# A two-stage graph kernel: node-table products in row groups of the array, and preparations moved ahead of softmax and edge pass

## The chip, the cores and the metric

One core of a Trainium2 chip. The metric is the device time of one execution in microseconds (us); the median of several runs counts. The engines are called PE (TensorE), DVE (VectorE), ACT (ScalarE), POOL (GpSimd) and SP (SyncE, whose queue issues most transfers).

## What is computed

`x` has 50,000 nodes of 128 features; 25,000 edges `src -> dst`, sorted by `dst`, have one of four types, the nodes one of three.

```python
h = maximum(layernorm(x), 0)
x = x + HGT(h)
h = maximum(layernorm(x), 0)
x = x + graph_conv(graph_conv(h, W1, b1), W2, b2)

def HGT(h):
    k, q, v = (per node type: h @ W[type] + b[type])
    att = sum_d(q[dst] * (k[src] @ rel_att[r])) * rel_pri[r] / 4      # 8 heads, r the edge's type
    alpha = softmax of att over the edges of one dst
    aggr = segment_sum(alpha * (v[src] @ rel_msg[r]), dst)
    trans = gelu(aggr) @ Wa[type] + ba[type]
    a = sigmoid(skip)[type]
    return layernorm(trans * a + h * (1 - a)) * ln_g[type] + ln_b[type]

def graph_conv(h, W, b):
    return relu(D_in^-0.5 A D_out^-0.5 h W + b)
```

A node without an incoming edge has `aggr = 0`, so its HGT result follows from its own row and three small tables of its type: an added row, a gain and a shift.

## The kernel before

One program with stages one behind the other; within a stage each engine has its own list of instructions, written in order in a step loop, and semaphores tie the lists together. Nothing reorders them.

**Setup** (L258 to L771, to about 272 us) counts degrees, normalizes the nodes into the table `xt`, and builds small tables. `tab9` holds, for each node type, the added row, gain and shift, each split into three bf16 parts that sum to a float: 9 rows, 384 columns (L461). `node_hot` is the matching one-hot table, 9 rows by node. `keep_row` holds for each edge whether it goes on in the segment of the edge before.

**Attention** (L790 to L1266) runs a loop of 208 steps. Step s handles edge tile k (128 edges, both ends) in pieces at fixed delays, and a pair of node tiles u; two steps make one node group of four tiles. Edge side: POOL gathers the two ends of tile s (L891); ACT and PE turn them; SP writes the tile's type flags to memory (L949, `type_row`) and loads them again, spread over all partitions (L944, `mask_in_t`, a ring of RM = 4 buffers); DVE multiplies them in (L1264, `hm`); PE projects (L1101 to L1110) and multiplies by the relation matrices in four 32-row bands (L1165, `rel`); DVE multiplies `rel` by the relation flags (L1217, `kvm`; SP loads the flags `rel_in` every 14 steps, four bands, L956); PE folds the result (L1152), DVE and ACT store scores and messages. Node side: SP loads rows and one-hot columns of group g (`node_load`, L930 `nxr`, L933 `noh`); PE makes the added row `cp` (L1080, at the head of a step) and gain and shift `gb` (L1091, five steps later) from `noh` and `tab9`; DVE adds, takes moments, scales and adds x (L1235 to L1256); POOL adds the second bias (L906) and takes the power -0.5 of the variance (L915, L920, in every second step). `rel`, `cp` and `gb` share four banks of PSUM.

At the head of each step DVE waits for `cp`, `gb` and `rel`:

```python
if on(s):
    dve.wait_ge(c_ready, s + 1)
if on(s - 5):
    dve.wait_ge(gb_ready, s - 4)
...
    dve.wait_ge(rel_ready, k + 1)
```

and at its end, before the mask product L1264, for `hs_ready` and for the load of the mask (`masks_in`). SP's order in a step: mask load, flag store, relation flags, a spill of gathered rows (L963), `node_load` of the next group (even steps), then an output (L971 or L976).

**Softmax** (L1278 to L1397) works on 112 partitions (14 blocks by 8 heads) of 1792 edges with scans along the edges: it loads `keep_row` eight times (four loads on SP, L1303, four on ACT, L1335), makes `reset` from it (L1372), scans for "seen a segment start" (L1373), scans the maximum (L1374), makes `gone` = -keep (L1375); ACT makes `preset` from `seen` (L1339).

**Edge pass** (L1400 to L1682) has 28 groups of seven tiles, in chunks of four and three. `decays(q)` (L1610, q = 0 to 3) makes the decay factors of one 32-row band of blocks on DVE; PE spreads weights and decays (L1555, L1556), DVE scans the messages (L1628, L1634); PE projects with the weights `w_a` (L1575), which DVE scales at the end of the first step (L1679). DVE also clears four one-hot buffers (L1614). Then come the two convolutions (L1689 to L1916), which the change does not touch.

## Time and profile before

| | |
|---|---|
| time, median of 3 runs | 2279.24 us (2278.76 to 2286.26) |
| profiled execution, span | 2490.6 us (the profile gives no other time of its own) |
| PE, DVE, ACT, POOL busy | 1575.9, 1737.1, 1176.9, 1623.9 us (63, 70, 47, 65%) |
| matmuls | 14080 |
| transfers | 325.8 MB, 131 GB/s over the span |

The span is that of one execution under the profiler. A timeline row gives the start in us from the span's start, the duration (of all instructions that the row joins, with their number as x4), the engine (SPq is SP's transfer queue, there the time of issuing), the line, the operation, what is written from what, and in brackets how long the engine sat idle before it and what released it. A matmul's row begins with its start, and its end is modelled; the distance from one row's start to the next tells more of its cost than its duration.

### The profile page before, as it was taken

Reading aid. Unit: us, or ns where it says so; the run is one execution under the profiler, and the core shown is the slowest. Engines: PE = TensorE matmul, PEld = TensorE weight load, DVE = VectorE, ACT = ScalarE, POOL = GpSimd, SP = SyncE. Lnnn points to the kernel's source line nnn. Section 1 sums busy time; section 2 is a strip of 40 time slices with the busy share of each in tenths; the row PEclk is TensorE's granted clock in tenths of the full one; section 3 lists DMA queues with packets and bytes.
Section 4 is the critical chain, followed back from the end, with each engine's and each line's share of the span. In section 5 each row is a group of like instructions: output and inputs, shape, how many; then the busy total and the mean of one; then the engine's idle time right before and its main releaser. Section 6 shows DMA issues by size and latency. Waiting matters only on the chain. (4 is left out here: it accounts for less than half of the span.)

```text
span 2490.6 us, 51072 instructions
## 1 busy us (share of the span) xinstructions
PE 1575.9 (63%) x14080; PEld 1167.3 (47%) x14080; DVE 1737.1 (70%) x5827; ACT 1176.9 (47%) x3585; POOL 1623.9 (65%) x1813
## 2 busy tenths in 40 slices
PE   5810399889999999998719999524445276751100
PEld 1200277777777777777607777323434143430000
DVE  7999588888888888888688999646778266641110
ACT  6910377777777777777525666312333222210000
POOL 0058778878878877888406677566663666667774
PEclk9955699999999999999959999755555555555555
DMA  7469676666666666666414555333333344431110
GB/s 178 110 204 327 178 164 166 160 155 166 165 165 164 166 166 161 165 166 157 111 36 135 167 172 165 90 84 106 103 105 98 73 91 88 93 78 48 42 40 26
DMA packets 422980, 325.80 MB, mean 131 GB/s; under 512 B 70832, under 2 KB 377363, under 8 KB 419733
## 3 DMA queue, kind: packets, MB, share of 16 engines
q1 hardware_dynamic: 386480, 230.75, 34.0%
q0 software_dynamic: 31360, 63.55, 13.3%
q10 hardware_dynamic: 4882, 28.42, 2.9%
q8 instruction: 118, 1.93, 0.3%
q14 instruction: 140, 1.14, 0.2%
HBM read 193.31 MB, written 132.49 MB: 131 GB/s over the span
## 5 line engine op out<-in xcount | busy, mean ns | idle before, releaser
L891 POOL DMA_INDIRECT att_xsd<-xt,ends_i x392 | 421.8, 1076 | 95.5 <-issue 91.7
L1217 DVE TENSOR_TENSOR att_kvm<-att_rel,att_rel_in 128x1024 f32<-128x1024 f32 x196 | 239.9, 1224 | 166.5 <-PE att_rel L1091 142.5
L1891 PE MATMUL conv_pm<-w,conv_sT 128*128 128x128 f32 x392 | 154.7, 498 | 271.0 <-issue 244.7
L1905 DVE TENSOR_TENSOR_SCAN conv_sT<-keep,conv_sT,conv_pT 128x128 f32<-128x128 bf16 x195 | 92.7, 476 | 263.9 <-DMA t<-conv_res 167.8
L1854 POOL DMA_INDIRECT conv_row<-t,idx x196 | 185.8, 948 | 131.3 <-issue 51.1
L1725 POOL DMA_INDIRECT conv_row<-ta,idx x196 | 185.5, 947 | 124.2 <-PE conv_pT L1764 56.2
L1891 PEld LDWEIGHTS conv_pm<-w,conv_sT 128*128 128x128 f32 x392 | 98.6, 312 | 346.4 <-issue 303.3
L1107 PE MATMUL att_proj<-att_hm,w_kv 128*128 128x128 f32 x1568 | 240.4, 276 | 0.0
L1859 POOL DMA_INDIRECT out_dram<-conv_res,out_i x196 | 193.5, 987 | 59.7 <-issue 59.4
L906 POOL TENSOR_TENSOR att_not<-att_nx,rb_all 128x256 f32<-128x256 f32 x196 | 169.6, 865 | 87.9 <-DVE att_nx L1256 52.1
L1107 PEld LDWEIGHTS att_proj<-att_hm,w_kv 128*128 128x128 f32 x1568 | 208.1, 193 | 0.0
L1764 PE MATMUL conv_pT<-ident,conv_row 128*128 128x128 f32 x196 | 82.7, 423 | 176.7 <-issue 81.1
L1010 ACT ACTIVATE att_nhb<-att_nxr 128x128 f32<-128x128 f32 x391 | 168.8, 478 | 32.5 <-DMA att_nxr<-xt 32.5
L1876 ACT ACTIVATE conv_row<-conv_row,ats 128x128 f32<-128x128 f32 x196 | 78.3, 401 | 214.5 <-DMA conv_row<-t,idx 159.6
L1495 POOL TENSOR_TENSOR edge_glm<-edge_gl,edge_mask 128x1536 f32<-128x1536 f32 (+1 forms) x56 | 156.0, 2786 | 26.9 <-ACT edge_gl L1517 20.0
L1020 ACT ACTIVATE att_hh<-att_xsd 128x128 f32<-128x128 f32 x392 | 169.0, 478 | 0.0
L1058 ACT ACTIVATE att_nx<-att_nx,att_nnm,att_nrs 128x128 f32<-128x128 f32 x391 | 168.7, 478 | 0.0
L1165 PEld LDWEIGHTS att_rel<-att_kvs,rel_w 32*128 32x128 f32 x3136 | 109.7, 185 | 123.6 <-issue 88.8
L1165 PE MATMUL att_rel<-att_kvs,rel_w 32*128 32x128 f32 x3136 | 142.9, 295 | 37.0 <-issue 26.3
L1152 PE MATMUL att_km<-att_kvm,att_fold 128*32 128x256 f32 x1568 | 126.8, 387 | 47.9 <-ACT msg_all L1027 25.0
L1105 PE MATMUL att_proj<-att_hs,w_kv 128*128 128x128 f32 x784 | 154.5, 278 | 0.4
L1754 ACT ACTIVATE conv_row<-conv_row,conv_nm,conv_sc 128x128 f32<-128x128 f32 x196 | 80.8, 482 | 156.2 <-DVE conv_nm L1826 113.7
(273 smaller groups left out, 4905.9 us busy)
## 6 DMA issues: line engine op xcount, KB each, us to landing
xt<-xr ACTq DMA_DIRECT2D x23, 1173.0 KB
att_nxr<-xt SPq DMA_DIRECT2D x97, 262.0 KB
att_mask_in_t<-type_row SPq DMA_DIRECT2D x196, 128.0 KB
ta<-att_nx SPq DMA_DIRECT2D x97, 256.0 KB
out_dram<-att_not SPq DMA_DIRECT2D x97, 256.0 KB
xr<-in_x_dram SPq DMA_DIRECT2D x20, 1088.0 KB
xd_rows<-att_xsd SPq DMA_DIRECT2D x196, 65.5 KB
edge_xr<-xd_rows SPq DMA_DIRECT2D x28, 458.5 KB
```

Source lines behind the costliest of these rows:

```text
L891: pool.indirect_dma_start(out=xsd[:, v, k, :], out_offset=None, in_=xt, in_offset=bass.IndirectOffsetOnAxis(ap=ends_i[:, n, k:k + 1], axis ...
L906: pool.tensor_tensor(not_[g % 2][:, js], nx1[g % RB][:, js], rb2_all[:].rearrange("p (o d) -> p o d", o=1).to_broadcast([P, len(tiles_of(u ...
L1010: m = nc.scalar.activation(nhb[:, u % 2, i], nxr[g % RN][:, j, 0:D], ACT.Relu, bias=nxr[g % RN][:, j, C_NA:C_NA + 1], scale=nxr[g % RN][:, ...
L1020: nc.scalar.activation(hh[:, w, e], xsd[:, v, e, 0:D], ACT.Relu, bias=xsd[:, v, e, C_NMR:C_NMR + 1], scale=xsd[:, v, e, C_RSTD:C_RSTD + 1] ...
L1058: m = nc.scalar.activation(nx1[g % RB][:, j], nx1[g % RB][:, j], ACT.Identity, bias=nnm[g % 2][:, j:j + 1], scale=nrs[g % 2][:, j:j + 1])
L1107: nc.tensor.matmul(kvc[:, e], w_kv[:, t, e], hm[:, w, 0, t - 1], start=False, stop=False)
L1165: m = nc.tensor.matmul(relp[:, i, e], rel_e[rows].rearrange("p r f -> p (r f)"), kvs[rows, k % 2, e], start=True, stop=True)
L1217: dve.tensor_tensor(kvm[:, w], relp, rel_in[:, v, BLOCKS[k % RT]:BLOCKS[k % RT] + 1].rearrange("p (o q) e -> p o q e", o=1).to_broadcast([ ...
L1725: pool.indirect_dma_start(out=row[:, n % RW1, :], out_offset=None, in_=ta, in_offset=bass.IndirectOffsetOnAxis(ap=idx[:, 0, n:n + 1], axis ...
L1854: pool.indirect_dma_start(out=row[:, n % RW2, :], out_offset=None, in_=t1, in_offset=bass.IndirectOffsetOnAxis(ap=idx[:, 1, n:n + 1], axis ...
L1859: pool.indirect_dma_start(out=out, out_offset=bass.IndirectOffsetOnAxis(ap=out_i[:, k:k + 1], axis=0), in_=res[:, k, :], in_offset=None, b ...
L1891: nc.tensor.matmul(pm[:, k % DEEP, 0:D], sT[:, k % R], w_2[:], start=True, stop=True).then_inc(m_ready, 1)
```

## The change

1. **Row groups.** `tab9` and `noh` are loaded four times, at partitions 0, 32, 64 and 96 (12 table loads instead of 3 in setup; four `noh` loads a node group instead of one). The two `cp` products of a step use bands 2 and 3 and the two `gb` products bands 0 and 1, each 32 rows deep instead of 128; `cp` moves so that each of the four products writes another bank.
2. **Keep rows.** The eight loads of `keep_row` go straight into `gone`, all on SP, ahead of the first node load of the attention stage. `seen` (now bf16) and the sign change of `gone` are made by DVE in step 4 of the attention loop. `reset` is made from the negated rows; softmax has neither loads nor the seen scan.
3. **Scaled weights.** The three scalings of `w_a` move from the edge pass to setup.
4. **Edge pass.** `decays` works in two pieces (64 and 48 partitions); the four one-hot buffers are cleared by POOL.
5. The ring of mask buffers goes from 4 to 3.

```diff
-                        sp.dma_start(tab9[0:K9, kind * D:(kind + 1) * D], par3[(3 + kind) * K9:(4 + kind) * K9]).then_inc(stored, 16)
-                    sp.wait_ge(stored, 16 * 13)
+                        for b in range(BANDS):
+                            sp.dma_start(tab9[b * BAND:b * BAND + K9, kind * D:(kind + 1) * D],
+                                         par3[(3 + kind) * K9:(4 + kind) * K9]).then_inc(stored, 16)
+                    sp.wait_ge(stored, 16 * 22)
...
+                        for t in range(TYPES):
+                            link(dve.tensor_scalar(w_a[:, t], w_a[:, t], a3[:, t:t + 1], None, ALU.mult))
...
-            RX, RM, RN, RO, RB = 6, 4, 6, 5, 6
+            RX, RM, RN, RO, RB = 6, 3, 6, 5, 6
...
-            relp, cp = rel[:, :, 0:2], rel[:, 2, 2:4]
+            relp, cp = rel[:, :, 0:2], rel[:, 2:4, 2]
...
                     sp.wait_ge(blank, RO + 2)
+                    for h in range(HEADS):
+                        sp.dma_start(gone[h:BH:HEADS], keep_row.rearrange("(b c) -> b c", b=NB)).then_inc(keep_in, 16)
...
-                        sp.dma_start(noh[g % RO][0:K9, 0:j * P], node_hot[:, n0:n0 + j * P]).then_inc(noh_in[g % RO], 16)
+                        for b in range(BANDS):
+                            sp.dma_start(noh[g % RO][b * BAND:b * BAND + K9, 0:j * P], node_hot[:, n0:n0 + j * P]).then_inc(noh_in[g % RO], 16)
...
-                            pe.wait_ge(noh_in[g % RO], g // RO * 16 + 16)
+                            pe.wait_ge(noh_in[g % RO], (g // RO + 1) * 16 * BANDS)
...
-                                lhs = noh[g % RO][:, bass.DynSlice(u % 2 * 2 + i, P, step=j)]
-                                m = nc.tensor.matmul(cp[:, i], lhs, tab9[:, 0:D], start=True, stop=True)
+                                rows = slice((2 + i) * BAND, (3 + i) * BAND)
+                                lhs = noh[g % RO][rows, bass.DynSlice(u % 2 * 2 + i, P, step=j)]
+                                m = nc.tensor.matmul(cp[:, i], lhs, tab9[rows, 0:D], start=True, stop=True)
...
+                                rows = slice(i * BAND, (i + 1) * BAND)
+                                lhs = noh[g % RO][rows, bass.DynSlice(u % 2 * 2 + i, P, step=j)]
+                                m = nc.tensor.matmul(gb[:, i], lhs, tab9[rows, CW:CW + GW], start=True, stop=True)
...
                             dve.wait_ge(masks_in[k % RM], k // RM * 16 + 16)
                             if k >= 2:
                                 dve.wait_ge(proj_ready, k - 1)
+                            if s == 4:
+                                dve.wait_ge(keep_in, 16 * HEADS)
+                                dve.tensor_tensor_scan(seen[:], gone[:], gone[:], 1.0, ALU.mult, ALU.min).then_inc(marks, 1)
+                                dve.wait_ge(marks, 1)
+                                dve.tensor_scalar(gone[:], gone[:], -1.0, None, ALU.mult).then_inc(marks, 1)
                             dve.tensor_tensor(hm[:, w], hs[:, w].rearrange("p e (o d) -> p e o d", o=1).to_broadcast([P, 2, OTHERS, P]),
                                               mask_in_t[:, k % RM], ALU.mult).then_inc(hm_ready, 1)
...
-                    dve.wait_ge(keep_in, 16 * HEADS)
-                    link(dve.tensor_scalar(reset, keepc[:], -1.0, -RESET, ALU.add, ALU.mult))
-                    dve.tensor_tensor_scan(seen[:], keepc[:], keepc[:], 1.0, ALU.mult, ALU.min).then_inc(seen_set, 1)
+                    link(dve.tensor_scalar(reset, gone[:], 1.0, RESET, ALU.add, ALU.mult))
                     link(dve.tensor_tensor_scan(top_m[:, 1:BC + 1], reset, att_all[:], RESET, ALU.add, ALU.max))
-                    link(dve.tensor_scalar(gone[:], keepc[:], -1.0, None, ALU.mult))
...
-                    def decays(q):
-                        own, away = band_of(q * PER, 0), band_of(q * PER, 1)
+                    def decays(h):
+                        own = slice(0, 2 * BAND) if h == 0 else slice(2 * BAND, BH)
+                        away = slice(2 * BAND, P) if h == 0 else slice(0, BH - 2 * BAND)
                         dve.scalar_tensor_tensor(turned[away], what[own], 1.0, gone[own], ALU.subtract, ALU.mult).then_inc(decay_set, 1)
...
-                        if s in (1, 2, 3):
-                            decays(s)
+                        if s == 1:
+                            decays(1)
...
-                        if s == 0:
-                            for t in range(TYPES):
-                                dve.tensor_scalar(w_a[:, t], w_a[:, t], a3[:, t:t + 1], None, ALU.mult).then_inc(wa_set, 1)
```

SP's queue at the start of the attention stage, before (`att_nxr` and `att_noh` are the node rows and one-hot columns, `type_row` the store of type flags ahead of a mask load):

```order
L930 DMA att_nxr<-xt 128x4x131
L933 DMA att_noh<-node_hot 9x512
L930 DMA att_nxr<-xt 128x4x131
L933 DMA att_noh<-node_hot 9x512
L963 DMA xd_rows<-att_xsd 128x131
L930 DMA att_nxr<-xt 128x4x131
L933 DMA att_noh<-node_hot 9x512
L949 DMA type_row<-att_typesT 6x128
```

and with the change:

```order
L933 DMA gone<-keep_row 14x1792 x8
L939 DMA att_nxr<-xt 128x4x131
L943 DMA att_noh<-node_hot 9x512 x4
L939 DMA att_nxr<-xt 128x4x131
L943 DMA att_noh<-node_hot 9x512 x4
L973 DMA xd_rows<-att_xsd 128x131
L939 DMA att_nxr<-xt 128x4x131
L943 DMA att_noh<-node_hot 9x512 x4
L959 DMA type_row<-att_typesT 6x128
```

The eight keep-row loads go first, and each node group issues four one-hot loads instead of one ahead of the first flag store.

DVE in step 4 of the attention loop, before:

```order
L1187 BN_AGGR att_nmv<-att_nst 128x2 x2
L1235 TENSOR_TENSOR att_nx<-att_nhb,att_rel 128x256
L1175 BN_STATS att_nst<-att_nx 128x6 x2
L1187 BN_AGGR att_nmv<-att_nst 128x2 x2
L1264 TENSOR_TENSOR att_hm<-att_hs,att_mask_in_t 128x512
```

and with the change:

```order
L1199 BN_AGGR att_nmv<-att_nst 128x2 x2
L1247 TENSOR_TENSOR att_nx<-att_nhb,att_rel 128x256
L1187 BN_STATS att_nst<-att_nx 128x6 x2
L1199 BN_AGGR att_nmv<-att_nst 128x2 x2
L1278 SCALAR_TENSOR_TENSOR seen<-gone 112x1792
L1280 TENSOR_SCALAR gone<-gone 112x1792
L1281 TENSOR_TENSOR att_hm<-att_hs,att_mask_in_t 128x512
```

The seen scan (shown as SCALAR_TENSOR_TENSOR) and the sign change of `gone` stand directly ahead of the first mask product.

DVE at the start of the edge pass, before:

```order
L1610 SCALAR_TENSOR_TENSOR turned<-what,gone 32x1792
L1614 MEMSET edge_oh 128x448 x4
L1628 TENSOR_TENSOR msg_all<-edge_wB,msg_all 128x512
L1634 SCALAR_TENSOR_TENSOR msg_all<-edge_dB,msg_all 128x512
L1628 TENSOR_TENSOR msg_all<-edge_wB,msg_all 128x384
L1634 SCALAR_TENSOR_TENSOR msg_all<-edge_dB,msg_all 128x384
L1679 TENSOR_SCALAR w_a<-w_a,a 128x128 x3
L1610 SCALAR_TENSOR_TENSOR turned<-what,gone 32x1792
```

and with the change:

```order
L1614 SCALAR_TENSOR_TENSOR turned<-what,gone 64x1792
L1630 TENSOR_TENSOR msg_all<-edge_wB,msg_all 128x512
L1636 SCALAR_TENSOR_TENSOR msg_all<-edge_dB,msg_all 128x512
L1630 TENSOR_TENSOR msg_all<-edge_wB,msg_all 128x384
L1636 SCALAR_TENSOR_TENSOR msg_all<-edge_dB,msg_all 128x384
L1614 SCALAR_TENSOR_TENSOR turned<-what,gone 48x1792
L1630 TENSOR_TENSOR msg_all<-edge_wB,msg_all 128x512
L1636 SCALAR_TENSOR_TENSOR msg_all<-edge_dB,msg_all 128x512
```

The clearing of the one-hot buffers and the weight scalings are gone from the list, and the second piece of decays follows on the first two chunks.

## Rows read from the trace of the kernel before

**Rows 1.** The table of stages: window, length, busy time (instructions) of PE to POOL, clock.

```profile
272.00:1237.00 965.00, 857.04 (x10582) 699.41 (x10582) 775.05 (x2263) 707.00 (x2364) 754.14 (x989) 0.98 0.66 159
```

**Rows 2.** Timeline of PE, one short and the start of a long step: start, duration.

```profile
709.27 0.73 PE L1165 MATMUL att_rel<-att_kvs,rel_w 32*128 32x128 f32 x16 [0.36 <-issue]
...
709.93 0.30 PE L1080 MATMUL att_rel<-tab,att_noh 128*128 128x128 bf16 x2
...
710.29 0.39 PE L1101 MATMUL att_proj<-att_hs,w_q 128*128 128x128 f32 x2
...
713.62 0.73 PE L1165 MATMUL att_rel<-att_kvs,rel_w 32*128 32x128 f32 x16
```

**Rows 3.** Timeline of DVE, the same stretch; in brackets idle before, and its releaser.

```profile
706.33 1.22 DVE L1217 TENSOR_TENSOR att_kvm<-att_rel,att_rel_in 128x1024 f32<-128x1024 f32 x1 [1.60 <-PE att_rel L1091]
...
710.54 1.23 DVE L1217 TENSOR_TENSOR att_kvm<-att_rel,att_rel_in 128x1024 f32<-128x1024 f32 x1 [0.28 <-PE att_rel L1091]
...
715.88 1.22 DVE L1217 TENSOR_TENSOR att_kvm<-att_rel,att_rel_in 128x1024 f32<-128x1024 f32 x1 [1.46 <-PE att_rel L1091]
```

**Rows 4.** Timeline of POOL, the same stretch.

```profile
709.75 1.11 POOL L906 TENSOR_TENSOR att_not<-att_nx,rb_all 128x256 f32<-128x256 f32 x1 [0.69 <-DVE att_nx L1256]
...
713.89 1.34 POOL L891 DMA_INDIRECT att_xsd<-xt,ends_i  x1 [0.30 <-issue]
...
719.30 1.11 POOL L906 TENSOR_TENSOR att_not<-att_nx,rb_all 128x256 f32<-128x256 f32 x1 [0.57 <-DVE att_nx L1256]
```

**Rows 5.** Timeline of the start of the softmax stage, all engines and queues.

```profile
1238.55 3.21 SPq L1303 DMA_DIRECT2D soft_keepc<-keep_row  x4
...
1243.73 1.20 DVE L1372 TENSOR_SCALAR turned<-soft_keepc 112x1792 f32<-112x1792 bf16 x1 [4.93 <-DMA soft_keepc<-keep_row]
...
1244.96 4.20 DVE L1373 TENSOR_TENSOR_SCAN soft_seen<-soft_keepc 112x1792 f32<-112x1792 bf16 x1
...
1249.09 3.86 DVE L1374 TENSOR_TENSOR_SCAN soft_top_m<-turned,what 112x1792 f32<-112x1792 f32 x1
...
1249.20 1.79 ACT L1339 ACTIVATE soft_preset<-soft_seen,soft_floor 112x1792 f32<-112x1792 f32 x1 [5.73 <-DVE soft_seen L1373]
...
1252.98 0.63 DVE L1375 TENSOR_SCALAR gone<-soft_keepc 112x1792 bf16<-112x1792 bf16 x1
```

**Rows 6.** Timeline of the start of the attention stage, SP's queue and DVE.

```profile
276.54 0.53 SPq L933 DMA_DIRECT2D att_noh<-node_hot  x1
...
280.61 0.37 SPq L963 DMA_DIRECT2D xd_rows<-att_xsd  x1
...
285.40 0.38 SPq L944 DMA_DIRECT2D att_mask_in_t<-type_row  x1
...
288.88 0.69 DVE L1264 TENSOR_TENSOR att_hm<-att_hs,att_mask_in_t 128x512 f32<-128x512 f32 x1 [0.70 <-DMA att_mask_in_t<-type_row]
...
292.69 0.42 DVE L1235 TENSOR_TENSOR att_nx<-att_nhb,att_rel 128x256 f32<-128x256 f32 x1 [3.12 <-ACT att_nhb L1010]
```

**Rows 7.** Timeline of a step with relation-flag loads, SP's queue and DVE.

```profile
624.30 2.44 SPq L956 DMA_DIRECT2D att_rel_in<-rel_row  x4
...
629.04 0.38 SPq L944 DMA_DIRECT2D att_mask_in_t<-type_row  x1
...
633.40 0.68 DVE L1264 TENSOR_TENSOR att_hm<-att_hs,att_mask_in_t 128x512 f32<-128x512 f32 x1
```

**Rows 8.** Timeline of the setup, DVE and SP's queue.

```profile
217.51 1.10 DVE L703 TENSOR_SCALAR rel_w<-rel_w,pri 128x32 f32<-128x32 f32 x4
...
242.76 1.17 SPq L461 DMA_DIRECT2D tab<-par  x1
```

**Rows 9.** Timeline of the start of the edge pass, DVE and PE.

```profile
1302.16 3.42 DVE L1679 TENSOR_SCALAR w_a<-w_a,a 128x128 f32<-128x128 f32 x3
...
1305.64 2.08 PE L1566 MATMUL edge_pc<-edge_hb,ident 128*128 128x512 f32 x2 [1.17 <-DVE w_a L1679]
...
1323.34 3.79 DVE L1610 SCALAR_TENSOR_TENSOR turned<-what,gone 16x1792 f32<-16x1792 f32 x1
```

More of the change, by code:

```diff
@@ L777, in hgt_then_graphconv @@
         att_all = what
+        gone = ab("gone", [BH, BC], BF16)
+        seen = ab("seen", [BH, BC], BF16)
         PER = BAND // HEADS
@@ L1269, in hgt_then_graphconv @@
         reset = turned[0:BH]
-        gone = ab("gone", [BH, BC], BF16)
         expand = ab("expand", [P, PER, P], F32)
@@ L1483, in _ @@
                 def _(pool):
+                    for b in four:
+                        pool.memset(oh[b][:], 0.0).then_inc(oh_blank, 1)
                     pool.memset(mh[:], -0.5).then_inc(half_set, 1)
@@ L1553, in spread @@
                             pe.wait_ge(scan_done, g * 2 + ck)
-                        own, away = band_of(blk, 0), band_of(blk, 1)
+                        own, away = band_of(blk, 0), band_of(blk, 2)
                         nc.tensor.matmul(wB[:, 0:w], expand[own, blk % PER], what[own, at:at + w], start=True, stop=True).then_inc(w_ready, 1)
```

24 lines of the change are left out of this document (5 added, 19 removed).

## Prediction

> **What bounds the kernel now.** I read the table of stages first. The attention stage, which holds the row-group products, takes 965 us of the span with TensorE's granted clock at 0.98 of its 2.4 GHz level, so no clock is to be won or lost there [rows 1]. The reader is to see in that row that no engine is near the end of its time: PE, DVE and POOL are busy for 857, 775 and 754 of 965 us. A loop between engines sets the pace, and the timelines of three engines over the same 20 us show it.
>
> One pair of steps (one node group, two edge tiles) takes 9.55 us on all three. DVE starts its large product L1217 at 706.33, 710.54 and 715.88: a short step of 4.21 us and a long one of 5.34 us [rows 3]. On PE the short step is full: from one set of relation products to the next 4.35 us pass with no idle between [rows 2]. The long step is different. Its relation products start at 713.62; they take 0.66 us (709.27 to 709.93) and the four node-table products behind them 0.36 us (709.93 to 710.29), so all that L1217 reads is there at about 714.64 [rows 2]. DVE starts at 715.88, after 1.46 us of idle [rows 3]. In between POOL is in its second gather, 713.89 to 715.23, and L1217 follows its end by 0.65 us [rows 4]. POOL in turn waits for DVE once in a pair, 0.69 and 0.57 us at L906 [rows 4]. So there is a closed loop: L1217 of the long step (706.33), 3.42 us to POOL's L906 (709.75), 5.48 us to the end of the second gather (715.23), 0.65 us to the next L1217 (715.88): 9.55 us, the pair. PE's node-table products don't lie in it, and POOL's own work in a pair is 9.55 - 0.57 = 8.98 us, more than PE's 2 x 4.35 = 8.70.
>
> **The change part by part.** The sum is made against the profiled execution, span 2490.6 us; that is 211 us longer than the median 2279.24, and I carry the differences over to the median unscaled.
>
> Products in row groups. The rows have an operation of this kind: 16 relation products of 32 rows take 0.66 us, 41 ns each [rows 2]. Four node-table products at that price take 0.165 instead of 0.36: 0.20 us a step (bounds: 0 if they do not overlap; 0.24 if only one wide product is left, estimated by columns as a third of the 0.36). By the loop above this falls into time that DVE spends waiting for POOL, so in the forecast I count nothing; if the cover were gone, it would be worth 0.20 x 196 = 39 us, or 20 us in the 98 short steps alone. The product is 32 rows deep instead of 128, but its weights keep 128 columns. The Trainium skill's page "TensorE: Matmul & The Clock Gate", section "LDWEIGHTS (loading the stationary operand)", says that a weight load costs by its columns and not by its rows, P/1.2 ns; an estimate by that page is 107 ns each, 0.43 us for four in series, and then nothing is saved. The 41 ns of the relation products, whose weights are 32 rows by 128 columns too, speak against a series here; by the rule the time is case C's below, by the row it may be A's.
>
> Loads of the node table. SP now issues four node_hot loads in a group instead of one: 3 x 0.53 = 1.59 us more on SP's queue in every even step [rows 6]. In an ordinary step the mask load is far enough ahead; I count 0 and treat the exception as a rival. The nine extra table loads in setup come last on SP's queue, where the last of three ends at 243.93 [rows 8], and the attention stage begins at 272 [rows 1]; at 1.17 us each they fit ahead of it: 0. The mask ring of three buffers instead of four makes the load for tile k wait for the mask product of tile k-3 instead of k-4; that product lies three steps, over 12 us, ahead of the load's own product, and the load only 4.36 us [rows 7]: 0.
>
> Start of attention. The queue now begins with eight keep-row loads at 3.21 / 4 = 0.80 us each [rows 5], 6.4 us, and three node groups lie ahead of the first type row with three more loads each, 9 x 0.53 = 4.8 us. SP stood idle from 277.07 to 280.61 [rows 6], which hides 3.5. The first mask load, on which DVE waited at 288.88 [rows 6], comes 6.4 + 4.8 - 3.5 = 7.7 us later (bounds 2.9, if the table loads find other idle time, and 11.2, if none is recovered). The seen scan and the sign change stand on DVE behind the wait for that mask and ahead of the first mask product, 4.13 + 0.63 = 4.8 us [rows 5]; DVE was idle for 3.12 us behind that product [rows 6], so 1.7 is left (0 to 4.8). Queued behind are all of DVE's steps from the fifth on. Sum for the start: +9.4.
>
> Softmax. DVE no longer waits 4.93 us for the keep rows, nor runs the scan (1244.96 to 1249.09, 4.13) and the sign change (0.63) [rows 5]: -9.7. ScalarE loses its four keep loads too, and its preset, 1.79 us, which the seen scan released, can now run beside the maximum scan of 3.86 [rows 5], so nothing new is late there.
>
> Scaled weights. Three scalings move to setup, where four of the like take 1.10 us [rows 8]: +0.8 (0 to 0.8). In the edge pass they took 3.42 us and PE waited 1.17 us for them [rows 9]. Decays in two pieces instead of four take away, among others, the one of 3.79 us that stands on DVE in the fourth step [rows 9]; what of it is on the path the rows don't show, between 0 and 3.79, and I take half, 1.9. Together -3.1 (-1.2 to -5.0). The four clearing writes of the one-hot buffers move from DVE to POOL at the stage's start, where neither holds PE's first products; I count 0, and no gain on DVE.
>
> Sum: -9.7 + 9.4 + 0.8 - 3.1 = -2.6, so 2276.6, said as 2277; profiled 2488. Own range, all bounds one way: -11.8 to +5.9, 2267 to 2285.
>
> **The rivals.** A, faster: PE sets the pace and every product saved counts. The wait of L1217 for POOL's gather would then be an effect of profiling. For it: the profiled execution is longer by 9%; if the pair is longer by the same share, it takes 9.55 x 2279.24 / 2490.6 = 8.74 us when not profiled, which is PE's 8.70; and the short step is full on PE [rows 2]. Against it: POOL's 8.98 us a pair shrinks in that account as well, and within the trace L1217 follows the gather, not the products. Worth 20 to 39 us: 2238 to 2257, say 2247.
>
> B, slower: the mask comes late wherever four relation-flag loads share the step. In that step the mask load was issued at 629.04 and its product ran at 633.40: a lead of 4.36 us [rows 7]. With 1.59 us more on the queue ahead of it 2.77 is left. At the start of attention the product ran 3.48 us after the issue of its load and had waited for it [rows 6]; at that price the product is 0.7 us late, in each of 14 rounds: +10; if the whole 1.59 counts, +22. It decides as soon as the landing takes over 2.77 us. Against it: the long step has over 1 us of idle on DVE that could take it. 2287 to 2299, say 2293.
>
> C, the row groups do not run side by side: four products in series take what today's four take, 0.36 us [rows 2], nothing is saved on PE, the time is the forecast's, 2277, and only the profile tells the two apart. Its chance, 0.05, lies within the forecast's. (This is what the rule of the weight load named above would give.)
>
> **How the numbers follow.** Forecast 0.42 (C 0.05 of it), because the loop closes to a hundredth of a microsecond without PE's products. A 0.39, because that loop is known only from an execution 9% too long. B 0.19. About 0.5%, 11.4 us, is what a measurement of this kernel can tell from no change: faster is below 2267.8, slower above 2290.6. The forecast with its own range is "same", A is faster, B is slower nearly throughout. Time: 2277. The range takes in the forecast's 2267 to 2285, A down to 2240 (its last 2 us, and what lies below, left out) and B up to 2296: 2240 to 2296.
>
> **What would show each step.** In the changed profile: DVE's first mask product of attention about 12 us later after the stage's start than before; reset directly at the start of softmax, and one scan of some 4 us fewer; no wait of PE for scaled weights in the edge pass. On PE, relation products to query products in about 0.83 instead of 1.02 us. Right: the pair still 9.5 us and L1217 of the long step still 0.6 us behind a gather's end. Wrong towards A: pairs of 9.1 to 9.3 us. Wrong towards B: mask products that wait for their load, once in 14 steps. The forecast is wrong altogether if the untraced time falls by over 11 us while the pair in the trace stays.

## The result: 2317 us, 1.5% slower, and the profile after

The changed kernel takes 2317.45 us (median of 4 runs, 2313.11 to 2320.02) against 2282.75 us of the kernel before: ratio 1.0151, interval 1.0129 to 1.0172. Here and below a ratio leaves out executions more than 1.5% longer than the fastest of the same kernel, while medians, lowest and highest times count all. The span of its profiled execution, 2315.2 us, is an ordinary one. That of the kernel before was not: 2490.6 us where its runs take 2282. So the kernel before was traced a second time (the first experiment, span 2281.9 us), and the comparison below uses that trace; rows 1 to 9 are from the long execution.

The table of stages (loop of the attention stage from the first L1217 to the last, softmax, edge pass, convolutions) of the kernel before in its second trace:

```profile
302.00:1146.00 844.00, 828.51 (x10499) 685.37 (x10498) 755.74 (x2204) 700.48 (x2319) 697.94 (x953) 1.00 0.71 178
...
1151.00:1208.00 57.00, 2.87 (x13) 1.57 (x13) 45.24 (x31) 9.85 (x8) 6.45 (x10) 0.50 0.04 10
...
1208.00:1514.00 306.00, 280.82 (x1904) 202.51 (x1904) 267.44 (x741) 174.34 (x448) 196.58 (x84) 0.95 0.53 150
...
1514.00:2281.00 767.00, 310.71 (x1176) 230.98 (x1176) 411.31 (x1667) 174.99 (x442) 564.59 (x588) 0.54 0.35 89
```

and of the changed kernel:

```profile
308.00:1195.00 887.00, 816.98 (x10510) 658.16 (x10506) 778.56 (x2205) 691.90 (x2321) 706.50 (x955) 0.98 0.70 172
...
1200.00:1248.00 48.00, 2.87 (x12) 1.57 (x12) 41.50 (x29) 9.74 (x8) 13.52 (x12) 0.50 0.01 2
...
1248.00:1548.00 300.00, 278.46 (x1904) 200.56 (x1904) 255.79 (x733) 174.40 (x448) 197.18 (x88) 0.96 0.54 153
...
1548.00:2315.00 767.00, 316.00 (x1176) 234.68 (x1176) 410.64 (x1666) 175.07 (x442) 563.90 (x588) 0.53 0.37 89
```

The loop starts 6 us later (302 to 308) and takes 887 instead of 844 us; softmax takes 9 us less, the edge pass 6, the convolutions the same 767. 6 + 43 - 9 - 6 is 34, the 33 us between the two spans (2281.9 and 2315.2). What was meant to gain outside the loop does gain; the loop loses more than all of it.

In the second trace of the kernel before, DVE's timeline of one pair of steps (L1217 again, compare [rows 3]) reads:

```profile
496.97 1.23 DVE L1217 TENSOR_TENSOR att_kvm<-att_rel,att_rel_in 128x1024 f32<-128x1024 f32 x1 [0.28 <-PE att_rel L1091]
...
499.84 0.39 DVE L1256 TENSOR_TENSOR att_nx<-att_nx,att_nxr 128x256 f32<-128x256 f32 x1
...
500.15 0.68 DVE L1264 TENSOR_TENSOR att_hm<-att_hs,att_mask_in_t 128x512 f32<-128x512 f32 x1
...
501.18 1.23 DVE L1217 TENSOR_TENSOR att_kvm<-att_rel,att_rel_in 128x1024 f32<-128x1024 f32 x1 [0.35 <-PE att_rel L1091]
...
505.47 1.22 DVE L1217 TENSOR_TENSOR att_kvm<-att_rel,att_rel_in 128x1024 f32<-128x1024 f32 x1
```

The two rows between the first two L1217 are the addition of x and the mask product, of which more below; POOL's of the same steps are

```profile
496.71 0.72 POOL L906 TENSOR_TENSOR att_not<-att_nx,rb_all 128x256 f32<-128x256 f32 x1
...
497.41 0.22 POOL L915 TENSOR_SCALAR att_nve<-att_nmv 128x4 f32<-128x4 f32 x1
...
497.80 1.04 POOL L920 TENSOR_TENSOR att_nrs<-att_nve,att_mh 128x4 f32<-128x4 f32 x1 [0.17 <-POOL att_nve L915]
```

L1217 follows itself after 4.21 and 4.29 us: a pair of 8.50, not 9.55, and no step in which L1217 waits for POOL's gather. PE was busy for 828.5 of 844 us, and L1217 waited for PE in 159 steps (the waits below): here PE sets the pace, or nearly. The closed loop of [rows 2 to 4] belongs to the long execution.

With the change, PE's relation products, node-table products and query product (compare [rows 2]):

```profile
603.95 0.73 PE L1177 MATMUL att_rel<-att_kvs,rel_w 32*128 32x128 f32 x16 [0.20 <-DVE att_nx L1260]
...
604.47 0.30 PE L1103 MATMUL att_rel<-tab,att_noh 32*128 32x256 bf16 x2
...
604.51 0.22 PE L1091 MATMUL att_rel<-tab,att_noh 32*128 32x128 bf16 x2
...
604.70 0.49 PE L1113 MATMUL att_proj<-att_hs,w_q 128*128 128x128 f32 x2
...
607.96 0.73 PE L1177 MATMUL att_rel<-att_kvs,rel_w 32*128 32x128 f32 x16
```

From the relation products to the query product 0.75 us pass instead of 1.02, and L1103 and L1091 start 0.04 us apart: the four products do run beside each other. Of the 0.27 us, 0.13 are theirs (604.47 to 604.70, 0.23 instead of 0.36); the other 0.14 come from the relation products ahead of them, which pass in 0.52 instead of 0.66. The step lasts 4.01 us from one set of relation products to the next, where 4.35 had been its length in [rows 2] and 4.21 to 4.29 the steps above. That is PE's part of the change as it was meant. What then holds DVE shows in the table of waits, of the changed kernel first (310 to 1190 us) and then of the kernel before (310 to 1130 us); a row gives engine, line waited at and what ended it, then us, times, longest:

```profile
DVE att_hm L1281 <- issue: 83.9, 69, 5.2
...
DVE att_kvm L1229 <- PE att_rel L1103: 5.3, 14, 0.7
...
SPq L959 <- ACT att_typesT L1061: 17.2, 22, 1.8
```

```profile
DVE att_kvm L1217 <- PE att_rel L1091: 55.2, 159, 0.7
DVE att_hm L1264 <- issue: 23.9, 23, 2.5
...
SPq L949 <- ACT att_typesT L1051: 92.4, 105, 3.8
```

DVE stands still for 83.9 us ahead of the mask product instead of 23.9. "Issue" says that the profile names no releaser; SP's row points to the place, and the experiments with masks ready and with ScalarE's queue below confirm it. SP's wait for the type flags (ACT's copy, at the flag store) falls from 92.4 to 17.2 us: SP used to be early for the flags, and is now behind them. The longest case, 5.19 us, in the timeline of SP and then of DVE:

```profile
609.78 0.37 SPq L954 DMA_DIRECT2D att_mask_in_t<-type_row  x1
...
610.20 0.72 SPq L959 DMA_DIRECT2D type_row<-att_typesT  x1
...
610.97 2.54 SPq L966 DMA_DIRECT2D att_rel_in<-rel_row  x4
...
614.07 0.69 SPq L939 DMA_DIRECT2D att_nxr<-xt  x1
...
614.80 2.43 SPq L943 DMA_DIRECT2D att_noh<-node_hot  x4
...
617.28 0.35 SPq L986 DMA_DIRECT2D ta<-att_nx  x1
...
617.73 0.39 SPq L954 DMA_DIRECT2D att_mask_in_t<-type_row  x1
```

```profile
622.78 0.69 DVE L1281 TENSOR_TENSOR att_hm<-att_hs,att_mask_in_t 128x512 f32<-128x512 f32 x1 [5.19 <-issue]
```

The flags of this tile were stored at 610.20. Its mask load goes out at 617.73, behind four relation-flag loads (2.54 us), a node load, four one-hot loads (2.43 us) and an output, and the product runs at 622.78.

The late mask is not the whole of the loop's 43 us. DVE waits 60 us more for masks and 50 us less for PE, but it is also busy for 778.6 instead of 755.7 us with the same instructions (first rows of the two tables of stages): 23 us are instructions that take longer, of which more below. And TensorE's granted clock in the loop is 0.98 instead of 1.00. It fell to 0.50, the 1.2 GHz level, in seven stretches, 34 us together, each one shortly after PE had stood idle for 1.6 to 2.5 us in a step with a late mask (in the case above for 2.14 us, there until the one-hot columns had landed too; PE waits for those four times, 5.9 us in all); in the kernel before it fell once. At half the clock, 34 us cost PE at most 17 us, an estimate. So a late mask costs more than the wait that bears its name.

The start of the stage (compare [rows 6]):

```profile
275.49 6.33 SPq L933 DMA_DIRECT2D gone<-keep_row  x8
...
291.52 0.38 SPq L954 DMA_DIRECT2D att_mask_in_t<-type_row  x1
...
295.14 3.89 DVE L1278 TENSOR_TENSOR_SCAN seen<-gone 112x1792 bf16<-112x1792 bf16 x1 [1.71 <-issue]
...
299.06 0.64 DVE L1280 TENSOR_SCALAR gone<-gone 112x1792 bf16<-112x1792 bf16 x1
...
299.63 0.67 DVE L1281 TENSOR_TENSOR att_hm<-att_hs,att_mask_in_t 128x512 f32<-128x512 f32 x1
```

Eight keep-row loads take 6.33 us; the first mask load goes out at 291.52 instead of 285.40, the scan and the sign change stand on DVE for 4.5 us behind it, and the first mask product runs at 299.63 instead of 288.88 (288.40 in the second trace). Softmax begins with `reset` and goes straight to the maximum scan (compare [rows 5]), and the second piece of decays in the edge pass takes 2.58 us where four pieces had stood (compare [rows 9]):

```profile
1200.89 1.19 DVE L1377 TENSOR_SCALAR turned<-gone 112x1792 f32<-112x1792 bf16 x1
...
1202.12 4.21 DVE L1378 TENSOR_TENSOR_SCAN soft_top_m<-turned,what 112x1792 f32<-112x1792 f32 x1
```

```profile
1255.64 2.58 DVE L1614 SCALAR_TENSOR_TENSOR turned<-what,gone 48x1792 f32<-48x1792 f32 x1
```

### The profile page after: what moved, and what is told of

Same layout as the page of the kernel before. It is cut to its first block and busy times, and to the rows that moved or that the text cites. A ratio compares the mean times of both kernels' runs of the same rounds, so it can differ in the third digit from the quotient of the medians.

```text
span 2315.2 us, 51373 instructions
## 1 busy us (share of the span) xinstructions
PE 1524.3 (66%) x14080; PEld 1127.5 (49%) x14080; DVE 1747.3 (75%) x5821; ACT 1175.4 (51%) x3585; POOL 1608.1 (69%) x1817
## 5 line engine op out<-in xcount | busy, mean ns | idle before, releaser
L898 POOL DMA_INDIRECT att_xsd<-xt,ends_i x392 | 414.0, 1056 | 96.4 <-issue 92.0
L1281 DVE TENSOR_TENSOR att_hm<-att_hs,att_mask_in_t 128x512 f32<-128x512 f32 x196 | 140.3, 716 | 98.3 <-issue 83.9
L913 POOL TENSOR_TENSOR att_not<-att_nx,rb_all 128x256 f32<-128x256 f32 x196 | 144.3, 736 | 66.1 <-DMA out_dram<-att_not 56.8
L1763 PE MATMUL conv_pT<-ident,conv_row 128*128 128x128 f32 x196 | 80.2, 410 | 107.0 <-ACT conv_row L1753 104.9
L1884 PE MATMUL conv_pT<-ident,conv_row 128*128 128x128 f32 x196 | 92.6, 472 | 81.5 <-ACT conv_row L1875 74.1
L1580 PE MATMUL edge_pc<-w_a,edge_glm 128*128 128x128 f32 x1176 | 143.2, 278 | 0.0
L1580 PEld LDWEIGHTS edge_pc<-w_a,edge_glm 128*128 128x128 f32 x1176 | 136.9, 194 | 0.3
## 6 DMA issues: line engine op xcount, KB each, us to landing
xr<-in_x_dram SPq DMA_DIRECT2D x20, 1088.0 KB, 11.2
```

The lines of the kernel that those rows point to most:

```text
L898: pool.indirect_dma_start(out=xsd[:, v, k, :], out_offset=None, in_=xt, in_offset=bass.IndirectOffsetOnAxis(ap=ends_i[:, n, k:k + 1], axis ...
L1580: m = nc.tensor.matmul(pc[g % 2][:, j], glm[ck][:, j - j0, t], w_a[:, t], start=False, stop=j == j1 - 1 and t == TYPES - 1)
```

## The experiments

Theory A: SP has one queue, in order, on which the flag store and the mask load stand behind every other transfer of the step; each issue more makes masks late, and a shorter step of PE only turns into a longer wait for them. Theory B names another cause, a different one in each experiment. Ratios are against the kernel before on the same chip; times are medians with lowest and highest.

**The kernel before again.** No edit.

> The kernel before, unchanged, to have a trace of an execution of ordinary length beside the changed kernel's (2315 us of span, where the first trace of the kernel before had 2491). The forecast's theory (the loop of POOL and DVE is real): the pair of steps is still 9.5 us and the saving of the span lies in the convolutions. The rival (that loop belongs to the long execution): the pair is at PE's 8.7 us or less, and the attention stage is at least 35 us shorter than the changed kernel's 925 us, since the changed kernel gains some 10 us behind it and is 35 us slower.

2281.3 us, ratio 1.000 (0.9989 to 1.0011). Shown above: the pair is 8.50 us and the loop 844 us. The loop of the forecast is gone.

**Row groups alone, all but the row groups, loads alone.** The first adds item 1 of the change to the kernel before, the second takes them out of the changed kernel. The third is the kernel before with

```diff
-                        sp.dma_start(noh[g % RO][0:K9, 0:j * P], node_hot[:, n0:n0 + j * P]).then_inc(noh_in[g % RO], 16)
+                        for b in range(BANDS):
+                            sp.dma_start(noh[g % RO][b * BAND:b * BAND + K9, 0:j * P], node_hot[:, n0:n0 + j * P]).then_inc(noh_in[g % RO], 16)
...
-                            pe.wait_ge(noh_in[g % RO], g // RO * 16 + 16)
+                            pe.wait_ge(noh_in[g % RO], (g // RO + 1) * 16 * BANDS)
```

> The kernel before with the row groups alone: four loads of each one-hot group, 32-row products in four bands. Theory 1 (the row groups with their loads cost the time, in the attention loop): ratio about 1.015 to 1.02, 2315 to 2330 us. Theory 2 (the keep rows at the start of attention cost it): ratio 1.00 or a little more, 2280 to 2290.

> The changed kernel without the row groups (one load, 128-row products); keep rows, seen scan, scaled weights, decays and clears as in the change. Theory 1: ratio below 1, by what softmax and edge pass gain less the later start, 2270 to 2282 us. Theory 2: ratio about 1.01 to 1.015, 2305 to 2315.

> The kernel before with four one-hot loads a group, but the table and the 128-row products as before (the added rows meet zeros of the table). If SP's queue is what the row groups cost: the time of the row groups alone, ratio 1.015 or more. If the products are what costs: ratio 1.00, within 5 us of the kernel before.

Row groups alone: 2314.3 us, ratio 1.0137 (1.0103 to 1.0171); its traced execution, the longest of five at 2871.6 us, had a granted clock of 0.54 and says nothing of the others. Loads alone: 2313.9 us, ratio 1.0141 (1.0124 to 1.0158). So three more issues a group cost the whole 1.4%, and the cheaper products give none of it back. The waits of the loads alone (310 to 1130 us, in an execution of 2322.2 us, the longest of four):

```profile
DVE att_hm L1265 <- issue: 61.8, 52, 3.6
...
SPq L950 <- ACT att_typesT L1052: 11.7, 15, 1.9
```

All but the row groups: 2302.2 us (2275.8 to 2310.3), ratio 1.0057 (1.0014 to 1.0100), between the two theories. Its executions lie far apart, and the traced one (2302.4 us) shows what a long one does: for its first 68 pairs the loop runs at 9.04 us a pair, but for a few of 9.5, then mostly at 8.6 and 8.5. One such pair on DVE and then on POOL:

```profile
502.34 1.22 DVE L1224 TENSOR_TENSOR att_kvm<-att_rel,att_rel_in 128x1024 f32<-128x1024 f32 x1 [0.28 <-PE att_rel L1098]
...
505.21 0.90 DVE L1263 TENSOR_TENSOR att_nx<-att_nx,att_nxr 128x256 f32<-128x256 f32 x1
...
506.04 1.22 DVE L1276 TENSOR_TENSOR att_hm<-att_hs,att_mask_in_t 128x512 f32<-128x512 f32 x1
...
511.38 1.23 DVE L1224 TENSOR_TENSOR att_kvm<-att_rel,att_rel_in 128x1024 f32<-128x1024 f32 x1 [0.28 <-PE att_rel L1098]
...
505.72 0.98 POOL L911 TENSOR_TENSOR att_not<-att_nx,rb_all 128x256 f32<-128x256 f32 x1
...
506.68 0.65 POOL L920 TENSOR_SCALAR att_nve<-att_nmv 128x4 f32<-128x4 f32 x1
```

502.34 to 511.38 is 9.04 us. DVE's L1263 takes 0.90 us where the same addition (L1256) takes 0.39 in the rows of the kernel before above, its mask product 1.22 instead of 0.68, while POOL's addition takes 0.98 instead of 0.72 and its small one 0.65 instead of 0.22. Instructions of the two engines that fall on each other take longer, and one pair after the other repeats it.

**One load a group; flags spread; three mask buffers; all mended.** One load writes 128 partitions from a table of 16 rows in memory, repeated eight times (row groups as in the change, the products over the 9 filled rows of each band):

```diff
+                        sp.dma_start(noh[g % RO][:, 0:j * P], node_hot[:, n0:n0 + j * P].rearrange("(o k) e -> o k e", o=1).to_broadcast([2 * BANDS, 16, j * P])).then_inc(noh_in[g % RO], 16)
```

Flags spread: the four loads of `rel_in` for block c no longer go out together in step 14c + 4; that of relation r goes out in step 14c - 3 + 2r, one each, all in odd steps, which have no node load:

```diff
-                        k = s - 4
-                        if on(k) and k % RT == 0:
-                            v, c = k // RT % 2, k // NB
+                        for r in range(RELS):
+                            c = (s - 4 + 7 - 2 * r) // RT if s >= 8 else 0
+                            k = c * RT
+                            if s != (4 if c == 0 else k + 4 - 7 + 2 * r) or not on(k):
+                                continue
+                            v = c % 2
```

Three mask buffers:

```diff
-            RX, RM, RN, RO, RB = 6, 4, 6, 5, 6
+            RX, RM, RN, RO, RB = 6, 3, 6, 5, 6
```

All mended is the change with one load a group, spread flags, and

```diff
-                    for h in range(HEADS):
-                        sp.dma_start(gone[h:BH:HEADS], keep_row.rearrange("(b c) -> b c", b=NB)).then_inc(keep_in, 16)
+                    sp.dma_start(gone[:], keep_row.rearrange("(b o c) -> b o c", b=NB, o=1).to_broadcast([NB, HEADS, BC])).then_inc(keep_in, 16)
...
+                            dve.tensor_tensor(hm[:, w], hs[:, w].rearrange("p e (o d) -> p e o d", o=1).to_broadcast([P, 2, OTHERS, P]),
+                                              mask_in_t[:, k % RM], ALU.mult).then_inc(hm_ready, 1)
                             if s == 4:
...
-                            dve.tensor_tensor(hm[:, w], hs[:, w].rearrange("p e (o d) -> p e o d", o=1).to_broadcast([P, 2, OTHERS, P]),
-                                              mask_in_t[:, k % RM], ALU.mult).then_inc(hm_ready, 1)
```

> The kernel before with the row groups, but one load of 128 partitions a node group instead of four: the one-hot table in memory has 16 rows (rows 9 to 15 copies, which meet zeros of the table), and the load repeats them eight times. Theory A (SP's queue is what the four loads cost: each issue more makes a mask load late; the 32-row products themselves save about 0.18 us a step): ratio 0.985 to 0.99, 2247 to 2260 us. Theory B (the products or the extra bytes cost): ratio 1.00 or more, 2280 to 2315.

> The kernel before with the four relation-flag loads of every 14th step issued one at a time in four odd steps ahead. Theory A: the pairs that hold these loads (9.0 to 11.0 us, where others take 8.43 to 8.57) fall to about 8.5, some 17 us less: 2264 to 2269 us. Theory B: the queue is not what holds those pairs; within 3 us of the kernel before.

> The kernel before with three mask buffers instead of four. If the ring is why the change without the row groups is slower than the kernel before (its attention stage ran pairs of 9.04 us for two thirds of the loop): 2295 to 2305 us. If not (the later start is, or the order of the first steps): within 3 us of the kernel before.

> The changed kernel with one node-table load a group, one keep-row load instead of eight, the seen scan behind the first mask product instead of ahead of it, and the relation-flag loads spread over odd steps. Theory A: 2281 less 15 (softmax and edge pass), 17 (flags) and 30 (products), and a few us more at the start: 2215 to 2230 us. Theory B: about 2265 or more, since only softmax and edge pass remain.

Flags spread: 2272.1 us, ratio 0.9963 (0.9934 to 0.9992); all but the first of the pairs with flag loads fell from 9.0 to 11.0 us to about 8.6, as theory A has it. Three buffers: 2282.7 us, ratio 1.0000 (0.9990 to 1.0009): nothing. One load: 2288.0 us, ratio 1.0014 (0.9997 to 1.0030): the loss is gone, but the gain did not come, a miss of theory A. DVE still waited 48.2 us at the mask product, and SP 195.1 us for the stored flags to land, where the kernel before waits 127.4: where SP had stood behind issues it now stood before the store's landing. In these waits the median from the store's issue to its landing was 3.9 us against 3.1 in the kernel before. The one load writes 128 KB a group where the four wrote 36; whether that is what holds the store up was not tried apart. DVE's own instructions took longer here too, 782.2 us in the loop instead of 755.6. All mended, 2273.9 us, ratio 0.9952 (0.9929 to 0.9975), was some 50 us above theory A and where theory B had put it, with the same waits (45.7 us at the mask product, 199.0 for the landing).

**Masks ready.** To see what the products are worth when no mask is late, the mask load reads a table of the same size that setup made. This leaves out the type masks in all three kernels.

```diff
-                            sp.wait_ge(trow_out[k % 4], k // 4 * 16 + 16)
...
-                            sp.dma_start(mask_in_t[:, v], type_row[n].rearrange("(e t) q -> e t q", e=2)[:, 1:TYPES].partition_broadcast(P)).then_inc(masks_in[v], 16)
+                            sp.dma_start(mask_in_t[:, v], rel_row[n].rearrange("(e t) q -> e t q", e=2).partition_broadcast(P)).then_inc(masks_in[v], 16)
```

> The kernel before with mask loads that read the relation flags of the tile (made in setup, the same size) instead of the type flags that SP has just stored: the load no longer waits for the store. It leaves out the type masks, so the products that they pick are others. Theory A (the mask chain, store, landing, load, landing, is what holds steps beyond PE's time): only the pairs with flag loads get shorter, 13 us as with the flags spread: 2265 to 2272 us. Theory B (something else holds them): 2280 to 2284.

> The changed kernel with mask loads of the same kind (type masks left out in the same way). Theory A: with masks in time, PE's step of 4.07 us sets the pace, pairs of about 8.15; the loop takes some 800 us instead of 886: 2225 to 2240 us, faster than the kernel before. Theory B (the four loads or the products cost by themselves): 2290 or more.

> The kernel before with row groups, one load a node group, spread flags, and mask loads of the same kind (type masks left out). Theory A: pairs of 8.0 to 8.15 us, 35 to 45 us less than the kernel before: 2237 to 2247 us. Theory B: 2270 or more, as with all mended (2274), whose pairs were 8.66 in the mean.

The kernel before with masks ready: 2283.2 us, ratio 0.9998 (0.9985 to 1.0012), a miss of theory A, as theory B had it: all but one of its pairs with flag loads stayed at 9.0 to 12.9 us. There the load is late because of what stands ahead of it on the queue, not because of the store it waits for. The changed kernel: 2287.6 us, ratio 1.0012 (0.9991 to 1.0033), 30 us less than with its own masks, and its wait at the mask product fell from 83.9 us to

```profile
DVE att_hm L1282 <- issue: 16.1, 17, 3.1
```

but it did not reach 2240. In the traced execution, the longest of ten (2275.6 to 2299.2 us), 57 of 97 pairs ran at 9.04 us. The third kernel, the one before with row groups, one load, spread flags and masks ready, took 2256.7 us, ratio 0.9909 (0.9879 to 0.9940), 10 us more than expected. Its traced execution (2281.2 us, the second longest of ten at 2253.7 to 2286.1) shows two paces: a third of its pairs ran at 8.42 us, with DVE busy for 195.6 of 196 us and POOL idle in little but the gaps of issuing, and the last third at 9.04. By an estimate from these pairs, a loop of 8.42 throughout would bring it to about 2259 us, near the median. So theory A names the wait rightly and takes PE's step for the next limit wrongly.

**Without row groups, mended.** All mended, with item 1 of the change and the one load taken out again:

```diff
-                        sp.dma_start(noh[g % RO][:, 0:j * P], node_hot[:, n0:n0 + j * P].rearrange("(o k) e -> o k e", o=1).to_broadcast([2 * BANDS, 16, j * P])).then_inc(noh_in[g % RO], 16)
+                        sp.dma_start(noh[g % RO][0:K9, 0:j * P], node_hot[:, n0:n0 + j * P]).then_inc(noh_in[g % RO], 16)
...
-                                lhs = noh[g % RO][rows, bass.DynSlice(u % 2 * 2 + i, P, step=j)]
-                                m = nc.tensor.matmul(cp[:, i], lhs, tab9[rows, 0:D], start=True, stop=True)
+                                lhs = noh[g % RO][:, bass.DynSlice(u % 2 * 2 + i, P, step=j)]
+                                m = nc.tensor.matmul(cp[:, i], lhs, tab9[:, 0:D], start=True, stop=True)
```

> The changed kernel without its row groups, with one keep-row load, the seen scan behind the first mask product and the flags spread: the parts that gain, without what makes masks late. Theory A: 2282 less 15 (softmax and edge pass) and 13 (flags), and 2 to 4 us more at the start: 2254 to 2260 us, below both kernels; single executions 20 to 40 us above it where the loop falls into pairs of 9.04 us. Theory B (row groups are worth their loads once the start is mended): slower than all mended, 2274.

2262.9 us (2262.4 to 2302.2), ratio 0.9913 (0.9894 to 0.9933), 3 us above what was expected. Four executions took 2262 to 2263 us, 11 us less than the median of all mended, and three 2292 to 2302, more than any of all mended; the traced one, 2291.9 us, ran its first 68 pairs at 9.04 us.

**Loads on ScalarE's queue; keep rows alone; a late keep load.** The loads alone with bands 1 to 3 issued by ScalarE at the head of its even steps:

```diff
+                        for g in ([0, 1] if s == 0 else [s // 2 + 1] if s % 2 == 0 and og(s // 2 + 1) else []):
+                            n0, j = g * NJ * P, jn(g)
+                            if g >= RO:
+                                act.wait_ge(gb_ready, 2 * (g - RO) + 2)
+                            for b in range(1, BANDS):
+                                act.dma_start(noh[g % RO][b * BAND:b * BAND + K9, 0:j * P], node_hot[:, n0:n0 + j * P]).then_inc(noh_in[g % RO], 16)
```

Beside it ran the kernel before with item 2 of the change and three mask buffers alone; and a version with spread flags, items 3 to 5 of the change, one keep-row load in step 21, and the scan in softmax as before:

```diff
+                        if s == 21:
+                            sp.dma_start(gone[:], keep_row.rearrange("(b o c) -> b o c", b=NB, o=1).to_broadcast([NB, HEADS, BC])).then_inc(keep_in, 16)
```

> The loads alone (four one-hot loads a node group, table and 128-row products as before), but three of the four issued by ScalarE. Theory A (SP's one queue, in order: the extra issues stand ahead of the store and the load of the mask): the mask is in time again, 2280 to 2290 us, where the same loads on SP took 2314. Theory B (the extra transfers slow the landing of every transfer, from whichever queue): 2305 to 2320.

> The kernel before with the keep-row part alone: eight loads ahead of the first node load, seen scan and sign change in step 4, three mask buffers; softmax without them. Theory A (the later start is the loss, softmax the gain, and the start sometimes leaves the loop in pairs of 9.04 us): 2278 to 2284 us where the loop runs in 8.5 us pairs (+6 at the start, -9 in softmax), 2300 to 2315 us where it does not, with both kinds among the executions. Theory B (pairs of 9.04 come from another part, scaled weights or decays): all within 2276 to 2285.

> The kernel before with the flags spread, scaled weights, decays and clears as in the change, and one keep-row load in the middle of the attention loop, its scan left in softmax: no later start, no early scan. Theory A: 2272 (flags spread) less 7 (edge pass) and 5 (wait for the keep rows): 2258 to 2263 us, below both kernels. Theory B (the pairs of 9.04 come with the edge part or the keep rows' place): executions about 2290 as often as in the run without row groups.

Loads on ScalarE's queue: 2287.8 us, ratio 1.0020 (1.0002 to 1.0038), where the same loads on SP took 2313.9. It is the place on SP's queue that costs, some 26 us. The Trainium skill's page "DMA: Bandwidth & Descriptors", section "Rules for kernel authors", says that spreading transfers over issuing engines saves only issue time, no bandwidth; the two runs agree, with those 26 us. The waits are nearer to those of the kernel before again:

```profile
DVE att_hm L1270 <- issue: 30.0, 25, 2.7
...
SPq L949 <- ACT att_typesT L1057: 63.1, 83, 2.6
```

Keep rows alone: 2305.5 us (2277.2 to 2318.0), ratio 1.0047 (1.0020 to 1.0074), one of twelve executions at 2277 us, the others from 2292 to 2318; theory A had named both kinds. In the traced one (2296.3 us) 48 pairs run at 9.04 us. The later start (or the scan in it; the two were not tried apart) leaves the loop there more often, by these times. The late keep load: 2260.9 us (2259.4 to 2300.4), ratio 0.9896 (0.9876 to 0.9915), as expected, with one of five executions at 2300.

**The same with row groups.** The last version with item 1 of the change and the edit of ScalarE's queue shown above, so that three of the four loads stand there.

> The version with flags spread and a late keep load, with the change's row groups added and three of their four loads issued by ScalarE. Theory A (the products save 0.18 us a step on PE, but POOL and DVE, full at about 8.42 us a pair, leave at most 0.1 us of it a pair, and a shorter step makes the mask late again): between 2250 and 2275 us, no clear gain over the 2261 without row groups. Theory B (row groups pay once their loads are off SP's queue): 2225 to 2240 us, pairs of 8.15.

Three of six runs took 2248.4 to 2248.9 us and three 2292.9 to 2296.7, longer than the kernel before; ratio 0.9850 (0.9821 to 0.9879), of the first three alone. They lie 1 to 2 us below theory A's range and far from theory B's. The traced execution is of the first kind. Its loop in the table of stages, and POOL's and DVE's rows of one pair:

```profile
310.00:1120.00 810.00, 785.05 (x10374) 635.33 (x10376) 800.70 (x2181) 690.92 (x2293) 686.14 (x945) 1.00 0.74 188
```

```profile
699.98 0.73 POOL L912 TENSOR_TENSOR att_not<-att_nx,rb_all 128x256 f32<-128x256 f32 x1
...
704.38 1.30 POOL L926 TENSOR_TENSOR att_nrs<-att_nve,att_mh 128x4 f32<-128x4 f32 x1 [0.17 <-POOL att_nve L921]
...
708.40 0.73 POOL L912 TENSOR_TENSOR att_not<-att_nx,rb_all 128x256 f32<-128x256 f32 x1
...
700.18 0.81 DVE L1276 TENSOR_TENSOR att_nx<-att_nx,att_nxr 128x256 f32<-128x256 f32 x1
...
704.39 0.38 DVE L1276 TENSOR_TENSOR att_nx<-att_nx,att_nxr 128x256 f32<-128x256 f32 x1
```

POOL's addition comes round after 8.42 us (699.98 to 708.40), and DVE is busy for 800.7 of 810 us, PE for 785.0: the limit is now DVE with POOL, 0.08 us a pair below the 8.50 that PE allowed before. DVE's addition takes 0.81 us where it falls on POOL's (699.98) and 0.38 where it falls on POOL's power, which then takes 1.30 us instead of the 1.04 in the kernel before: one or the other is longer here too. Row groups are worth some 12 us at most (2261 to 2249, by the shorter executions), with three of four loads off SP's queue; with all four on it the kernel before got 32 us slower (2314.3).

## Why the prediction was wrong, step by step

- **What bounds the kernel.** The forecast rested on the loop of POOL and DVE in [rows 2 to 4]. It was real in that execution and absent in an ordinary one. Rival A had asked the right question (the trace is 9% too long) and its pair of 8.74 us was near: 8.50. POOL's 8.98 us a pair was no work that had to be done in that time: POOL came round in 8.42 in the last experiment.
- **Products in row groups.** The count of 0 came out by luck, for the reason given was wrong. The four products save 0.13 us (0.20 was forecast), the relation products another 0.14 that nobody had counted, and the step is 0.2 us shorter. None of it reaches the end: not because of the loop with POOL, but because the mask is late, and because DVE and POOL stand close behind PE when it is not (masks ready: 2287.6 us with the change, 2283.2 without). Case C, four loads of weights in series, is refuted by the 0.04 us between the starts of L1103 and L1091. Each of the four weight loads takes 0.11 us in the trace, and they start within 0.04 us of each other. The estimate of 107 ns for one load by the Trainium skill's page "TensorE: Matmul & The Clock Gate", section "LDWEIGHTS (loading the stationary operand)", fits; the 0.43 us for a series of four is above the 0.23 us that the four took (604.47 to 604.70). The same page, in the section "The mechanism" on row tiling, says that the weight load of another row group overlaps with a product in flight; with that the trace agrees.
- **Loads of the node table: the step that failed.** "In an ordinary step the mask load is far enough ahead; I count 0 and treat the exception as a rival." The lead of 4.36 us was read in steps of 4.8 us in the mean; in steps of 4.3 us the same chain had little left, and DVE waited for masks in 23 steps even before the change. With three issues more it waited in 69, 83.9 us in all: the term that was put at 0. Rival B had the place, the mechanism and the sign, and priced it in 14 steps at 1.59 us, 22 at most; the loads alone cost 32 us and the loop of the changed kernel 43, because masks came late in 69 steps and not in 14, and because longer instructions of DVE and a lower clock of PE came with them.
- **Start of attention.** First mask product 10.8 us later by the rows (11.2 by the second trace), against 12 by the forecast; of it 6 us reach the loop, against 9.4.
- **Softmax** gave 9 us (9.7 forecast), **the edge pass** 6 (3.1 forecast, bound 5.0): PE no longer waits for scaled weights, and the gain is above the bound. That the decays were more on the path than half of their 3.79 us is likely, but no run tried the parts of the edge pass one by one.
- **Range.** 2240 to 2296 ended below the result because rival B's own upper end, 2299, was too low.

## What to carry to other kernels

Before pricing a cheaper instruction, compare the traced execution's time with the runs': a limit that holds only in a longer execution is no limit. A queue that works in order is priced by what stands behind the added issue and how much lead that has when everything else is at its shortest, not in the step that is traced; moving the issues to another engine's queue settles whether it is the queue. The late masks did not come alone here: PE's granted clock fell behind them, and DVE's instructions fell on POOL's. And a saving on the busiest engine is worth no more than the distance to the next one: here 0.08 us a pair, of 0.4 saved.

## What was not expected of the hardware

DVE and POOL stretch each other's instructions when they fall together (0.39 to 0.90 us and 0.72 to 0.98 us for the same shapes), and the loop can settle in such a phase: pairs of 9.04 us for the first 48 or 68 pairs in three traces and, by the times alone, in some executions of a kernel and not in others. What chooses the phase stays open; kernels with a later or denser start of the loop showed it more often, and one with row groups and masks ready fell into it in mid-loop. Not every instruction of DVE is touched. In the mean over 310 to 1110 us, from the kernel before to the change without its row groups (2302.2 us), the addition with both inputs in SBUF, the memory that the tiles lie in (L1256, L1263), goes from 392 to 587 ns and the mask product from 686 to 895; L1217 and the product with the gain, with one input in PSUM, stay (1223 and 1218 ns, 412 and 409). The Trainium skill's page "GPSIMD Engine Reference", section "Specifications", says that GpSimd's interfaces to SBUF are shared with VectorE and contended when VectorE's instruction has two inputs in SBUF; L1263 and the mask product have two each, and these rows agree. With one load of 128 partitions instead of one of nine, SP's wait for a stored row to land grew from 127 to 195 us, cause not tried.
